# Joining carried rows and nodes in one stage, sums of layer 0 in quarters, and a reordered mixer loop in a two-layer graph network

### What is the reference?

```python
xn = layernorm(x)
x = x + gnn0(xn, edges) + mix0(xn)
x = x + ffn0(layernorm(x))          # gate scores from a graph attention over 65536 other edges
xn = layernorm(x)
x = x + gnn1(xn, edges) + mix1(xn)
x = x + ffn1(layernorm(x))          # a shared and eight routed experts, two per row
```

```python
e = leaky_relu(s[src] + t[dst], 0.2)
ex = exp(e - segment_max(e, key)[key])
den = segment_sum(ex, key)
agg = segment_sum(ex[:, :, None] * h[other], key) / den[key]
```

### Which lines change?

1. `carry_rows` and `merge_nodes` are replaced by `join_nodes`. The carried row stays in SBUF (`row`, 128 x (W + 1)); for each node tile a one-hot matrix `pick[:, t, :]` is made, and PE multiplies it with `row`, so that the carried row of every node arrives in PSUM. Only the row of the node's end is gathered (25 indirect DMAs, with an own buffer for each group). Layer 0 joins all 25 tiles in one group, by operations over all tiles; layer 1 in five groups, and adds straight into `m.X` with weights that are divided already. The two division blocks and the reload of own rows are gone.
2. In layer 0 the sums are made in four quarters of 128 columns inside the big block: quarters 0 and 1 between the experts and the sort `s1`, quarters 2 and 3 behind the sort. They run in place in `near`, which has 24 columns an edge instead of 20; the results are stored by quarter on SyncE, and the experts' reloads move to SyncE, two behind a point in the sort, one behind its end, one into a block ahead of the join. `combine0` takes them in the order 1, 2, 3, 0.
3. In the layer norm of layer 1, GpSimd adds the shift `L1_mix_ln2_b` to `m.X`, five tiles at a time; the vector engine adds each node's own row into `m.X` where it has no edge. Three more loads stand on SyncE ahead of the attention vectors.
4. In the mixer the second norm is two operations with the gain and the root folded in; the key sum's table has 4 columns; its products give one value per node and head, whose reciprocal is spread over 32 columns each and turned by PE. The order of the calls on ScalarE and the vector engine is new, the last chunk stands in the loop, the sums chain through the ring's buffers without a copy, and a gather into the ring waits for the sums of the tile that reads the buffer last.

The core of the diff:

```diff
+def join_nodes(m, tag, ed, sp_, H, F, GT, last, result, r_stored, add_nodes, own_e=None, early=None, late=None):
...
+                for t in range(NT):
+                    pool.indirect_dma_start(out=ends[t // GT][:, t % GT, :], out_offset=None, in_=result,
+                                            in_offset=bass.IndirectOffsetOnAxis(ap=end_i[:, t:t + 1], axis=0)
+                                            ).then_inc(rows[t // GT], 16)
...
+                for t in range(NT):
+                    dve.tensor_scalar(pick[:, t, :], node[:, :], less[:, t:t + 1], final[:, :], ALU.is_equal, ALU.mult)
...
+                for g in range(NG):
...
+                    dve.wait_ge(carried, (g + 1) * GT)
+                    for j in range(0, GT, per_bank):
...
+                        dve.tensor_copy(mc[:, js, :], rc[:, :, HF + H:W])
+                        dve.tensor_copy(part[:, js, :], rc[:, :, HF:HF + H])
+                        dve.tensor_copy(wc[:, js, :], use.unsqueeze(2).broadcast_to((P, n, H)))
...
+                    dve.wait_ge(rows[g], 16 * GT)
...
+                pe.wait_ge(row_ready, 1)
                 for t in range(NT):
...
+                    pe.matmul(m.ps[bank][:P, lo:lo + W + 1], pick[:, t, :], row[:, :], start=True, stop=True
+                              ).then_inc(carried, 1)
...
 def gat_edges(...):
...
                     ex.store(sp)
+                    keep(0)
+                    keep(1)
                     s1.sync(sp)
+                    sp.wait_ge(s1.negated, 1)
+                    ex.reload(sp, 1)
+                    ex.reload(sp, 2)
+                    sp.wait_ge(sorted1, 1)
+                    ex.reload(sp, 3)
+                    keep(2)
+                    keep(3)
...
                     s.spread(dve)
+                    dve.drain()
+                    logits(0)
+                    logits(1)
+                    sums(0)
+                    sums(1)
                     dve.wait_ge(ex.freed, 4 * (NCH + 1))
                     s1.vector(dve)
+                    dve.drain().then_inc(sorted1, 1)
+                    logits(2)
+                    logits(3)
+                    sums(2)
+                    sums(3)
...
 class Gnn1Nodes(NodeProduct):
...
+    def beside(self, pool, normed):
+        pool.wait_ge(self.shift_loads.sem, self.shift_loads.all)
+        for t in range(0, NT, 5):
+            pool.wait_ge(normed, t + 5)
+            x = self.m.X[:, t * D:(t + 5) * D].rearrange("p (t d) -> p t d", d=D)
+            pool.tensor_tensor(x, x, self.shift[:, :].unsqueeze(1).broadcast_to((P, 5, D)), ALU.add
+                               ).then_inc(self.shifted, 1)
...
+            if t % 5 == 0:
+                dve.wait_ge(self.shifted, t // 5 + 1)
+            dve.scalar_tensor_tensor(x, self.row[j][:, 0:D], self.none[:, t:t + 1], x, ALU.mult, ALU.add)
...
 def sums_and_mix1(...):
...
                     if t >= R:
                         pool.wait_ge(stored[j], 16 * (t // R))
+                        pool.wait_ge(summed, t - R + 2)
...
+                def second_norm(c):
...
+                    for j in range(nt):
+                        xx = m.X[:, (c * CT + j) * D:(c * CT + j + 1) * D]
+                        dve.scalar_tensor_tensor(xx, y2[c % 2][:, j, :], r[:, j:j + 1], xx, ALU.mult, ALU.add)
...
+                for c in range(LAST + 1):
                     t = c * CT
+                    reciprocals(c)
                     logits(t)
+                    attention(c)
+                    if c < LAST:
+                        logits(t + 1)
+                    sums(t)
+                    first_variance(c)
+                    if c < LAST:
+                        sums(t + 1)
+                    first_norm(c)
+                    if c:
+                        second_variance(c - 1)
                     if c >= 2:
-                        after_feed_forward(c - 2)
...
+                        second_norm(c - 2)
```

More of the change, by code:

```diff
@@ L286, in _ @@
                     product.store(sp)
+                @block.gpsimd
+                def _(pool):
+                    product.beside(pool, normed)
             def root(act):
@@ L1739, in top_two, with _ @@
+        with nc.Block() as block:
+            @block.sync
+            def _(sp):
+                sp.wait_ge(r_stored, 64)
+                ex.reload(sp, 0)
+        join_nodes(m, "gj", ed, spread, H, F, NT, last, result, (r_stored, 64), add_nodes, own_e,
+                   Arena(spread.ke[:, :, :].rearrange("p t h -> p (t h)"), cols * H).take,
+                   Arena(near[:, NT * D:], cols * W - NT * D).take)
 def top_two(dve, s, E, gt, eq, low, sel):
@@ L2353, in load @@
         self.loads(sp, self.bias[:, 0:D], io["L1_gnn_W_b"].partition_broadcast(128))
+        self.shift_loads(sp, self.shift[:, :], io["L1_mix_ln2_b"].partition_broadcast(P))
+        with self.m.nc.allow_non_contiguous_dma(reason="one word per node"):
+            for i in range(2):
+                self.bound_loads(sp, self.bound_i[:, i, :], nodes_of(self.starts, i))
         for i in range(2):
@@ new lines, in gnn1_edges_mix1, with add_nodes @@
+        none = m.sb("he_none", [P, NT])
+        def add_nodes(dve, ts, re, rc, we, wc, den, read):
+            dve.tensor_scalar(none[:, ts], spread.has[:, ts], -1.0, 1.0, ALU.mult, ALU.add)
+            dve.drain()
+            dve.tensor_tensor(den, den, none[:, ts].unsqueeze(2).broadcast_to((P, ts.stop - ts.start, H)), ALU.add)
+            dve.drain()
+            dve.reciprocal(den, den)
+            dve.drain()
+            dve.tensor_tensor(we, we, den, ALU.mult)
+            dve.tensor_tensor(wc, wc, den, ALU.mult)
+            dve.drain()
+            for rows, w in ((re, we), (rc, wc)):
+                for j in range(ts.stop - ts.start):
+                    for h in range(H):
+                        lo = (ts.start + j) * D + h * F
+                        x = m.X[:, lo:lo + F]
+                        done = dve.scalar_tensor_tensor(x, rows(j)[:, h * F:(h + 1) * F], w[:, j, h:h + 1], x,
+                                                        ALU.mult, ALU.add)
+                    if rows is rc:
+                        done.then_inc(read, 1)
+                dve.drain()
```

636 lines of the change are left out of this document (320 added, 316 removed).

### What does the profiler show before the change?

The page is one execution under the profiler, slowest core; times in us unless marked ns, Lnnn a source line. Parts: engine busy times, 40 slices in busy tenths (PEclk is TensorE's granted clock), DMA queues, the critical chain, the costliest instruction groups (busy, mean ns, idle before and its releaser), DMA issues. The chain is left out here.

```text
span 3668.8 us, 46561 instructions
## 1 busy us (share of the span) xinstructions
PE 2295.4 (63%) x14200; PEld 1693.0 (46%) x14200; DVE 1918.7 (52%) x4517; ACT 1384.9 (38%) x3055; POOL 1323.2 (36%) x1276
## 2 busy tenths in 40 slices
PE   3477646355579996664000386777760368999996
PEld 3352233354446664442000365555550346888874
DVE  5889824477511116896658567777744531111112
ACT  3359724465322112476000127777640112222221
POOL 0000005000077777777050067777706051000033
PEclk9799868676589996898555687888875589999998
DMA  1220021200032222311230236666622124545532
GB/s 57 75 98 0 6 48 34 100 1 0 4 70 76 43 42 57 94 36 7 88 127 2 62 88 217 196 215 202 196 82 72 60 55 161 182 180 186 196 103 75
DMA packets 166243, 329.47 MB, mean 90 GB/s; under 512 B 68140, under 2 KB 126812, under 8 KB 157940
## 3 DMA queue, kind: packets, MB, share of 16 engines
q0 software_dynamic: 66656, 153.23, 14.8%
q1 hardware_dynamic: 98944, 162.06, 13.3%
q10 hardware_dynamic: 520, 12.80, 0.8%
HBM read 220.15 MB, written 107.51 MB: 89 GB/s over the span
## 5 line engine op out<-in xcount | busy, mean ns | idle before, releaser
L1634 POOL DMA_INDIRECT ge_near<-gat_src,s_other x512 | 524.5, 1024 | 163.1 <-issue 163.1
L2622 POOL DMA_INDIRECT he_buf<-wh_dram,s_other x400 | 393.4, 984 | 122.5 <-issue 122.5
L177 PE MATMUL bank<-ident,XN 125*128 125x125 f32 x250 | 53.2, 339 | 442.9 <-DVE XN L276 400.9
L2270 ACT ACTIVATE x_hT<-bank,x_w 128x256 f32<-128x256 f32 x256 | 121.4, 474 | 370.8 <-PE bank L2247 370.8
L177 PEld LDWEIGHTS bank<-ident,XN 125*128 125x128 f32 x250 | 40.7, 189 | 452.4 <-DVE XN L276 402.6
L2730 ACT ACTIVATE he_buf<-he_buf,he_e 128x128 f32<-128x128 f32 x800 | 236.4, 387 | 2.5
L2256 PE MATMUL bank<-x_w,x_hT 128*128 128x256 f32 x1024 | 229.4, 382 | 6.9 <-ACT x_hT L2270 6.7
L2247 PE MATMUL bank<-x_xT,x_w 128*128 128x256 f32 x1024 | 227.8, 381 | 7.4 <-DMA x_w<-in_L_ffn_packed,x_rows 7.4
L1938 DVE TENSOR_TENSOR XN<-bank,arena 125x256 f32 (+1 forms) x100 | 42.5, 425 | 334.4 <-PE bank L1911 334.4
L367 POOL DMA_INDIRECT g_near<-xt_dram,g_idx x25 | 30.5, 1219 | 516.6 <-SPq L488 509.3
L2247 PEld LDWEIGHTS bank<-x_xT,x_w 128*128 128x128 f32 x1024 | 195.5, 191 | 34.4 <-issue 7.6
(11 more groups left out here) (667 smaller groups left out, 6027.2 us busy)
## 6 DMA issues: line engine op xcount, KB each, us to landing
he_result<-he_buf SPq DMA_DIRECT2D x25, 2080.0 KB, 7.8
XN<-s_a_dram SPq DMA_DIRECT2D x57, 512.0 KB
x_y<-XN SPq DMA_DIRECT2D x24, 500.0 KB
x_x<-zero SPq DMA_DIRECT2D x1, 8192.0 KB, 26.8
ge_near<-gat_src,s_other POOLq DMA_INDIRECT x512
x_xs<-x_x SPq DMA_DIRECT2D x32, 256.0 KB, 8.7
x_y<-x_ys SPq DMA_DIRECT2D x32, 256.0 KB
he_buf<-wh_dram,s_other POOLq DMA_INDIRECT x400, 2.9
```

Source lines behind the costliest of these rows:

```text
L177: last = pe.transpose(m.ps[j][:, k * P:(k + 1) * P], m.XN[:, bass.ds(t * D + k * 128, 128)], m.ident[:P, :P])
L1634: pool.indirect_dma_start(out=G[:, c, :], out_offset=None, in_=m.gat_src, in_offset=bass.IndirectOffsetOnAxis(ap=ed.other[:, c:c + 1], axis=0)
L2270: act.activation(hT[j][:, f, :], m.ps[f % 4][:, 0:TS], ACT.Gelu, bias=w[j][:, OB1 + f:OB1 + f + 1]).then_inc(acted, 1)
L2622: pool.indirect_dma_start(out=buf[j][:, c, 0:HF + H], out_offset=None, in_=m.wh_dram, in_offset=bass.IndirectOffsetOnAxis(ap=ed.other[:, t ...
```

### How fast was the old version?

| | us |
|---|---|
| median of three runs | 3677.37 |
| profiled execution | 3670.55 |
| its span in the trace | 3668.8 |
| PE busy | 2295.4 (63%) |
| vector engine (DVE) busy | 1918.7 (52%) |
| ScalarE (ACT) busy | 1384.9 (38%) |
| GpSimd (POOL) busy | 1323.2 (36%) |

### Did it help?

Change in run time: -4.8%.

The changed kernel takes 3502.1 us (median of four, 3494.5 to 3511.1) against 3678.4 for the kernel before: a ratio of 0.9522, interval 0.9492 to 0.9552, so 176 us less. The forecast was 3500. That the total fits this well is partly luck.

A forecast was written before the change was run, and what follows sets the result against it. No engine was busy for two thirds of the span, so the bound was read stage by stage. -108 + 10 - 10 - 68 = -176 from 3670.6 gave 3494.6, on the median's footing 3501, rounded to 3500; range 3462 to 3545.

The forecast's parts named there:

- Layer 0, -108: Layer-0 sums in quarters and new join: gates start at 1853.5 instead of 1961.6, -108 us (bounds -80 and -120).
- half: Layer-0 sums: two of the four quarters, at 17 us each, take 34 us (bounds 28 and 40).
- All rows are there, the 28 us wait is gone: Layer 0, after the sort ends at 1756: no wait for gathered rows, second half ends at 1790 instead of 1805.4.
- Layer norm, +10: Layer norm of layer 1: added loads +4, one more operation per tile +4, GpSimd's shift +2, sum +10 us.
- the loads: Layer norm of layer 1: three loads added on SyncE ahead of the attention vectors delay the preparation, +4 us (0 to +14).
- the shift: Layer norm of layer 1: GpSimd's five additions, taken at 1.8 us each, cost +2 us (0 to +14).
- port and bounds bind in the layer norm: Rival, layer norm: every GpSimd add blocks a waiting vector operation, attention vectors come 14 us late; +18, 3518; chance 0.06.
- the per-tile operation: Layer norm of layer 1: one more operation of about 0.45 us per tile, mostly hidden by stores, +4 us (0 to 12).
- Mixer, -10: Layer-1 mixer loop: gathers pace it at 41 us a chunk, lag and last tile come back, -10 us (+20 to -25).
- Join of layer 1, -68: From the last sum to the third layer norm: 81 us instead of 149, -68 us (bounds -50 and -80).
- slower than before: Rival, mixer loop: the ring of four row buffers puts gathers and sums in series, +252 us, 3753; chance 0.02.
- does not do what it says: Rival: second half still waits for rows, joins for their gathers as long as before; about 3670; chance 0.02.

The follow-up runs named there:

- shift_on_vector: Changed kernel with the five shift additions moved from GpSimd to the vector engine, at the end of the layer-1 layer-norm stage: 3475.4 us, ratio 0.9475.
- mixer_before: Changed kernel with the mixer and loop order of the kernel before, the shift added there and not by GpSimd: 3499.4 us, ratio 0.9511.
- scan_gaps: Changed kernel with a drain of the vector engine after every fourth of the 32 scans of each sort: 3490.8 us, ratio 0.9519.
- layer0_only: Kernel before with the changes of layer 0 alone (sums in quarters, reloads in the sort, new join): 3560.5 us, ratio 0.9687.
- shift_after_norms: Changed kernel with GpSimd's five shift additions starting only when all 25 norms are done: 3487.8 us, one execution.

### Why was the prediction right, and where not?

*Layer 0, -108; measured -97 with a stall.* Every length of the sum held within 4 us (half 33.7 for 34, sort 305, store and stage end 5.8 for 7.5, join 52.1 for 56). The sentence "All rows are there, the 28 us wait is gone" failed in this execution: it took the gathers' end, 1743.5, from one execution of the kernel before and did not ask what held their pace. In that trace too the gathers beside the 32 scans took 1.6 us each. Nor is the slack large. Without a long gather the gathers now end 6 us before the sort (1744.1 against 1750.1 in shift_on_vector); here they end 8.9 us after it, and the last quarter waits 14.2; in mixer_before they end 1.7 after it and the quarter waits 3.3. So my estimate from these numbers is that some 4 us of lateness are free, and what comes on top is paid. In the old order the gathers end last in any case, and all of it is paid. scan_gaps shows that the scans are the cause. Layer 0 without a long stall is -111 by the stages of layer0_only (sort's start to the gates' first operation 402.3 us against 552.1, and 38.6 of shift).

*Layer norm, +10; measured +21.4.* The two mis-sized terms are the loads (+4 forecast, +7.8 measured: one pair held the vector engine 9.1 us in layer 0, and I let too much of that hide) and the shift (+2 forecast, +12.7 measured up to the first row). The rival "port and bounds bind in the layer norm" came true in its mechanism, at a chance of 0.06: the stage is 11.4 us over the forecast, where the rival stood 18 over it. (The two upper ends that it names, 14 for 4 and 14 for 2, would be 22.) My own price for the addition was 1.8 us; it measured 2.9, the estimate from the GPSIMD Engine Reference (section 3.1) of the Trainium skill was 2.8. The step that failed is the overlap: the +2 has the additions lie beside the norms, which have only one tensor input from SBUF, while each of the first four in fact held them up for most of its length (18.4 us of norms against 8.2 without them). The SBUF page of the Trainium skill ("Who interferes with whom") also says that a `tensor_scalar` or a copy can hold both port pairs in a two-port mode and then excludes GpSimd; shift_after_norms agrees, with 2.9 us for a copy of two columns. The rest of the stage, with the per-tile operation, is 0.9 us longer where +4 stood: it is hidden by the stores, for which the vector engine waits 2.3 us in all instead of 10.3.

*Mixer, -10; measured -19.5.* The mechanism was right: the gathers pace the loop at 41.0 us, with idle time for rows and none for roots. The size was off since I read the old chunk as 41.4 us from one pair of rows; ten chunks of the kernel before take 42.5 each (2215.6 to 2641.0), so 1.5 us comes back in each where the two rows promised 0.4. The loop's own period was put at 40 and is 37.

*Join of layer 1, -68; measured -69.7.* By the steps forecast. One number was right by luck: the parts listed for a group add up to 10.7 us and not to the 11.4 that were used, and a group measured 11.5.

In profiled executions the misses are +11.3 (layer 0), +11.4 (layer norm), -9.5 (mixer), -1.7 (join) and +5 (the rest), together 16.5. The mixer's cancels that of the layer norm; what is left of the others does not show in the medians, because of where the two profiled executions lie among the runs of their kernels. That is luck. The range, 3462 to 3545, would have held each miss alone. The rivals "slower than before" (gathers and sums in series) and "does not do what it says" fall: GpSimd waits 0.6 us in all on sums at 16 gathers, and both joins halved.

Open is where the 5 us of the rest in the two profiled executions come from.

### What carries over to other kernels?

An operation moved to GpSimd "beside" the vector engine need not be free: here it held up the operations of the vector engine that took all their tensor inputs from SBUF, a copy of two columns too, and one with an input from PSUM ran on. Ask what the vector engine runs meanwhile, and whether some wait of the vector engine's own (here 12.6 us at a stage's end) would hide the operation for nothing. When a change counts on a stream of transfers to be done in time, ask what paces the stream, and look in more than one execution: here 6 us between the last gather and the sort's end did not cover a gather of 12 us or more. And a period is read from ten repetitions, not from one.

### What was not expected of the hardware?

A stream of indirect gathers issued by GpSimd can be starved by vector instructions. Beside 32 scans of 0.94 us a gather's issue took 1.6 us instead of 0.95, and in eight of eleven executions one issue was held 6 to 25 us, until 0.8 us after the last scan; in the three executions with a drain after every fourth scan, for 2 us, none took over 1.8. Probably of the same kind is the gather of 6.5 us beside the scans of the second quarter, in every execution of the quarters: it too ends 0.7 us after the last of them. The additions of 1280 elements on GpSimd cost 2.9 us each, and four of them stretched 25 norms from 8.8 to 18.4 us.
